# Interleaved matmul orders, more PSUM banks and split evictions in a two-sequence transformer layer

## What was changed

The layer-norm input gets two buffers, and the transposed one keeps one. The first projections run over the 16 row blocks outermost, with all five output pieces inside. The rope query stage uses both halves of `psA` without waiting for the tile before, its scratch is bf16, and its weights are loaded by GpSimd with a cast. The head preparation rotates over six banks instead of two. The head output is evicted in four parts as they finish. In the scores, the output projection and the last product the order of the matmuls changes. In the last stage the normalized input has two buffers, and ScalarE evicts the transposes. The factor build is emitted behind the rope weight loads; its start condition stays.

```diff
-        xs = rsb("xs", [128, D], F32)
+        xs = [rsb(f"xs{i}", [128, D], F32) for i in range(2)]
...
-        rope1 = rsb("rope1", [128, 1024], F32)
-        rope2 = rsb("rope2", [128, 1024], F32)
+        rope1 = rsb("rope1", [128, 1024], BF16)
+        rope2 = rsb("rope2", [128, 1024], BF16)
...
-            for ci, (off, wdt) in enumerate([(1024, 512), (1536, 64)]):
-                for kb in range(16):
...
+            for kb in range(16):
+                for cci in range(5):
+                    if cci < 3:
+                        dst, do, wdt, woff = psA, cci * 512, 512, cci * 512
+                    elif cci == 3:
+                        dst, do, wdt, woff = psB, 1024, 512, 1536
+                    else:
+                        dst, do, wdt, woff = psB, 1536, 64, 2048
...
-            for cci in range(3):
-                for kb in range(16):
-                    E("tensor", lambda e, ti=ti, kb=kb, cci=cci: e.matmul(
-                        out=psA[:, cci * 512:(cci + 1) * 512],
...
         for kb in range(12):
-            E("sync", lambda e, kb=kb: e.dma_start(
+            E("gpsimd", lambda e, kb=kb: e.dma_start(
                 out=rope1[:].rearrange("p (h j) -> p h j", j=DR), in_=pe_cols(kb)),
...
-            if tt == 0:
+            if tt < 2:
                 bw += slot_marks["A"]
             else:
-                bw.append((c_bpe_ev, c_bpe_ev.n))
-            for cci in range(2):
-                for kb in range(12):
+                bw.append((c_bpe_ev, bpe_ev_at[tt - 2]))
+            for kb in range(12):
+                for cci in range(2):
...
-            last = {0: None, 1: None}
+            banks = [(psA, 0), (psA, 512), (psA, 1024), (psA, 1536),
+                     (psB, 1024), (psB, 1536)]
+            last = {i: None for i in range(6)}
             for i, (g, extra) in enumerate(groups):
-                bsel = i % 2
-                boff = 1024 + 512 * bsel
+                bsel = i % 6
+                bps, boff = banks[bsel]
...
                         rhs=KnT[hb][:, q0:q0 + wd], start=True, stop=False),
                       waits=(w0 if first else []))
                     first = False
+                for (q0, wd) in _chunks(0, krange):
                     E("tensor", lambda e, hb=hb, qt=qt, q0=q0, wd=wd, ps=ps: e.matmul(
...
+                            avw += [m for m in prep_psA if m]
...
-                      waits=avw,
-                      inc=(c_av if q0 + wd == S else None))
+                      waits=avw, inc=c_av)
+                    if kt == min(NT - 1, (q0 + wd - 1) // 128):
+                        qc = q0 // 512
+                        E("scalar", lambda e, h=h, qc=qc: e.activation(
+                            out=ot_stage[h % 2][:, qc * 512:(qc + 1) * 512],
+                            in_=psA[:, qc * 512:(qc + 1) * 512], func=AF.Copy),
...
-            E("scalar", lambda e, h=h: e.activation(
-                out=ot_stage[h % 2][:], in_=psA[:, :], func=AF.Copy),
-              waits=ow, inc=c_ot_ev)
...
-            for cci in range(4):
-                for hh in range(NH):
+            for hh in range(NH):
+                for cci in range(4):
...
-        ln2_bf = rsb("ln2_bf", [128, D], BF16)
+        ln2_bf = [rsb(f"ln2bf{i}", [128, D], BF16) for i in range(2)]
...
-                E("vector", lambda e, g=g, gs=gs, bi=bi, ps=ps: e.tensor_copy(
-                    out=ln2T[bi][:, g * 512:(g + 1) * 512], in_=ps[:, gs:gs + 512]),
+                E("scalar", lambda e, g=g, gs=gs, bi=bi, ps=ps: e.activation(
+                    out=ln2T[bi][:, g * 512:(g + 1) * 512], in_=ps[:, gs:gs + 512],
+                    func=AF.Copy),
...
-                for kb in range(16):
+            for kb in range(16):
+                for cci in range(4):
```

More of the change, by code:

```diff
@@ L86, in build_nc @@
 def build_nc():
-    nc = bass.Bass("TRN2", target_bir_lowering=False)
+    nc = bass.Bass("TRN2", target_bir_lowering=False,
+                   dynamic_dma_scratch_size=16384)
     x_in = nc.dram_tensor("x", [NSEQ, S, D], F32, kind="ExternalInput")
@@ L141, in build_nc @@
     c_bias = ch("bias")
-    c_x = ch("xload")
+    c_x = [ch("xload0"), ch("xload1")]
     c_lnv = ch("lnv")
@@ L241, in _emit_seq @@
         open_right()
-        xs = rsb("xs", [128, D], F32)
+        xs = [rsb(f"xs{i}", [128, D], F32) for i in range(2)]
         ln1_bf = rsb("ln1_bf", [128, D], BF16)
-        ln1T = [rsb(f"ln1T{i}", [128, D], BF16) for i in range(2)]
+        _l1t = rsb("ln1T", [128, D], BF16)
+        ln1T = [_l1t, _l1t]
         qa_n = rsb("qa_n", [128, QL], BF16)
         ckv_n = rsb("ckv_n", [128, KVL], BF16)
-        rope1 = rsb("rope1", [128, 1024], F32)
-        rope2 = rsb("rope2", [128, 1024], F32)
+        rope1 = rsb("rope1", [128, 1024], BF16)
+        rope2 = rsb("rope2", [128, 1024], BF16)
         cos_t = rsb("cos_t", [128, NT * DR], F32)
@@ L283, in _emit_seq @@
         wa_done = c_wa.n
-        if sq == 0:
-            emit_f_build()
         ln1_base = c_ln1.n
@@ L290, in _emit_seq @@
             ti = tt % 2
[L291 to L300, removed]
+            xw = list(gate) if tt == 0 else ([] if tt == 1 else [(c_ln1, ln1_base + tt - 1)])
+            E("sync", lambda e, sq=sq, tt=tt, ti=ti: e.dma_start(
+                out=xs[ti][:], in_=x_in[sq, tt * 128:(tt + 1) * 128, :]),
+              waits=xw, inc=c_x[ti], inc_amt=16)
+            E("vector", lambda e, ti=ti: e.reduce_sum(
+                out=stat1[:, 0:1], in_=xs[ti][:], axis=AX.X, negate=True),
+              waits=[(c_x[ti], c_x[ti].n)], inc=c_lnv)
+            E("scalar", lambda e, ti=ti: e.activation(
+                out=ptpool[:, 0:D], in_=xs[ti][:], func=AF.Square, accum_out=stat1[:, 1:2]),
+              waits=[(c_x[ti], c_x[ti].n)] + ([(c_av, c_av.n)] if (sq > 0 and tt == 0) else []),
               inc=c_sc)
@@ L324, in _emit_seq @@
                 ([(c_trL, c_trL.n)] if tt > 0 or sq > 0 else [])
-            E("scalar", lambda e: e.activation(
-                out=ln1_bf[:], in_=xs[:], func=AF.Identity,
+            E("scalar", lambda e, ti=ti: e.activation(
+                out=ln1_bf[:], in_=xs[ti][:], func=AF.Identity,
                 bias=stat1[:, 6:7], scale=stat1[:, 5:6]),
@@ L348, in _emit_seq @@
                     out=ln1T[ti][:, g * 512:(g + 1) * 512], in_=psB[:, gs:gs + 512]),
-                  waits=[(c_trL, c_trL.n)], inc=c_trL_ev)
+                  waits=[(c_trL, c_trL.n), (c_qa, c_qa.n), (c_ckv, c_ckv.n)],
+                  inc=c_trL_ev)
             cw = [(c_trL_ev, c_trL_ev.n), (c_wa, wa_done)]
@@ L357, in _emit_seq @@
                 cw.append((c_ckv_ev, c_ckv_ev.n))
-            for ci, (off, wdt) in enumerate([(1024, 512), (1536, 64)]):
-                for kb in range(16):
-                    E("tensor", lambda e, ti=ti, kb=kb, off=off, wdt=wdt: e.matmul(
-                        out=psB[:, off:off + wdt],
+            qw = [(c_trL_ev, c_trL_ev.n)]
+            if sq == 0 and tt == 0:
+                pass
+            elif tt == 0:
+                qw += slot_marks["A"]
+            else:
+                qw.append((c_qa_ev, c_qa_ev.n))
+            for kb in range(16):
[4 more added lines that the diff above has]
+                        dst, do, wdt, woff = psB, 1024, 512, 1536
+                    else:
+                        dst, do, wdt, woff = psB, 1536, 64, 2048
+                    E("tensor", lambda e, ti=ti, kb=kb, dst=dst, do=do, wdt=wdt, woff=woff: e.matmul(
+                        out=dst[:, do:do + wdt],
                         lhsT=ln1T[ti][:, kb * 128:(kb + 1) * 128],
-                        rhs=wa_bf[:, kb * 2112 + 1536 + (off - 1024):kb * 2112 + 1536 + (off - 1024) + wdt],
+                        rhs=wa_bf[:, kb * 2112 + woff:kb * 2112 + woff + wdt],
                         start=(kb == 0), stop=(kb == 15)),
-                      waits=(cw if (ci == 0 and kb == 0) else []),
-                      inc=(c_ckv if kb == 15 else None))
+                      waits=((qw + cw) if (cci == 0 and kb == 0) else []),
+                      inc=((c_qa if cci == 2 else (c_ckv if cci == 4 else None))
+                           if kb == 15 else None))
             E("scalar", lambda e: e.activation(
@@ L485, in _emit_seq @@
               waits=[(c_wpe, c_wpe.n)], inc=c_wpef)
+        if sq == 0:
+            emit_f_build()
+        bpe_ev_at = {}
         for tt in range(NT):
@@ L500, in _emit_seq @@
                       waits=(bw if (cci == 0 and kb == 0) else []),
-                      inc=(c_bpe if kb == 11 else None))
+                      inc=(c_bpe if (kb == 11 and cci == 1) else None))
             pe = psA[:, base:base + 1024].rearrange("p (h j) -> p h j", j=DR)
@@ L505, in _emit_seq @@
             sin_hi = sinn_t[:, tt * DR + 32:(tt + 1) * DR].unsqueeze(1).broadcast_to([128, NH, 32])
-            rw = [(c_bpe, c_bpe.n)]
+            rw = [(c_bpe, c_bpe.n), (c_bpe_ev, c_bpe_ev.n)]
             if tt >= 2:
@@ L520, in _emit_seq @@
```

(82 more changed lines are left out.)

## The computation

```python
x = L0_attn_hidden_states                       # (16, 2048, 2048) f32
x = x + attn(layernorm(x), ...)
x = x + ffn(layernorm(x), factors, bias)

def attn(h):                                    # 16 heads, D_NOPE 128, D_ROPE 64, D_V 128
    q = rmsnorm(h @ Wqa, q_a_ln_w) @ Wqb        # 2048 -> 1536 -> 16 * 192
    ckv = h @ Wkva                              # 2048 -> 512 + 64
    kv = rmsnorm(ckv[..., :512], kv_a_ln_w) @ Wkvb
    # the 64 rope columns of q and k are rotated; k's are shared by the heads
    p = softmax(causal(q @ k.T * 192 ** -0.5))
    return (p @ v).reshape(...) @ Wo

def ffn(h):                                     # 8 factors of 2048 x 2048
    return einsum('btd,rde->bte', h, factors) / sqrt(8) + bias
```

## Where the time went without the edit

| what | value |
|---|---|
| median of 5 runs | 8494.93 us (8324.47 to 8600.38) |
| the profiled execution's own time | 8234.77 us |
| its span on the slowest core | 8233.2 us |
| TensorE matmuls busy | 4777.3 us (58%) |
| VectorE busy | 2136.7 us (26%) |
| ScalarE busy | 2239.0 us (27%) |
| mean granted TensorE clock, all cores | 0.716 to 0.718 |
| chain that ended last | PE 38%, ACT 20%, DVE 20%, issue 9%, DMA 9% |

### Its profile

One profiled execution on the slowest core, in us unless ns is written; L12 is line 12 of the kernel. 1 busy time (PEld: TensorE's weight loads), 2 busy tenths in 40 slices (PEclk: granted clock), 3 DMA queues, 4 the chain that ended last, 5 costly groups with the idle time before them and its releaser, 6 DMA issues.

```text
span 8233.2 us, 65980 instructions; the slowest of 8 cores (8188.2 to 8233.2 us)
## 1 busy us (share of the span) xinstructions
PE 4777.3 (58%) x19923; PEld 1834.3 (22%) x20288; DVE 2136.7 (26%) x4465; ACT 2239.0 (27%) x4345; POOL 182.1 (2%) x276
## 2 busy tenths in 40 slices
PE   3554655655656565766635545566565656639556
PEld 1221211211212111322212212212121221214222
DVE  2332323223222232221123313232322323213111
ACT  1220233333333433110012202434334343321000
POOL 0000000000000000000000000000000000000000
PEclk8776766766767666877767766767676676759777
DMA  3001266666300001531130010000000000033211
GB/s 74 31 26 45 55 136 134 133 137 134 76 17 15 17 11 39 161 128 54 59 83 31 31 42 25 20 11 15 17 15 17 14 18 11 11 88 142 107 62 56
DMA packets 288225, 472.89 MB, mean 57 GB/s; under 512 B 138257, under 2 KB 224401, under 8 KB 251025
## 3 DMA queue, kind: packets, MB, share of 16 engines
q0 software_dynamic: 39168, 193.48, 12.1%
q1 hardware_dynamic: 234898, 216.44, 8.6%
q10 hardware_dynamic: 13824, 58.73, 1.8%
HBM read 401.75 MB, written 100.66 MB: 61 GB/s over the span
## 4 chain that ended last, share of the span: by engine, by line
PE 38%; ACT 20%; DVE 20%; issue 9%; DMA 9%; another core or an unknown queue 2%; DVEq 1%; SPq 1%; ACTq 1%; POOL 0%; POOLq 0%
DVE stat L740 8%; ACT ptpool L743 8%; PE psB L610 5%; ACT ptpool L814 5%; PE psA L406 4%; PE psA L1023 3%; PE psB L1023 3%; DMA stage_w_u<-wkvb 3%; PE psA L834 3%; PE psA L495 3%; PE psA L899 3%; PE psB L899 3%; PE psB L798 3%; DMA r1f_u<-r_s 2%
## 5 line engine op out<-in xcount | busy, mean ns | idle before, releaser
L814 ACT ACTIVATE ptpool<-psB 128x512 bf16<-128x512 f32 (+3 forms) x1280 | 655.3, 532 | 798.4 <-PE psB L803 775.3
L725 PE MATMUL psA<-KnT_u,QnT_u 128*128 128x512 bf16 (+2 forms) x640 | 328.9, 514 | 774.7 <-ACT ptpool L743 706.5
L834 PE MATMUL psA<-ptpool,Vh_u 128*128 128x512 bf16 (+3 forms) x1250 | 386.6, 355 | 303.3 <-DVE ptpool L821 216.4
L725 PE MATMUL psB<-KnT_u,QnT_u 128*128 128x512 bf16 (+1 forms) x606 | 336.4, 555 | 326.5 <-ACT ptpool L743 326.5
L743 ACT ACTIVATE ptpool<-psB,stat 128x256 bf16<-128x256 f32 (+7 forms) x256 | 312.5, 1221 | 688.1 <-DVE stat L740 688.1
L798 PE MATMUL psB<-QnT_u,KnT_u 128*128 128x512 bf16 (+1 forms) x1214 | 415.2, 354 | 92.1 <-ACT ptpool L814 68.5
L803 PE MATMUL psB<-QpeTa_u,kpeT_aug 66*128 66x512 bf16 (+3 forms) x1280 | 458.2, 358 | 8.4 <-issue 5.2
L743 ACT ACTIVATE ptpool<-psA,stat 128x128 bf16<-128x128 f32 (+7 forms) x256 | 284.6, 1112 | 603.5 <-DVE stat L740 603.5
L754 DVE TENSOR_TENSOR stat<-stat 128x1 f32<-128x1 f32 x512 | 81.4, 159 | 1326.5 <-ACT stat L748 1326.5
L610 PE MATMUL psB<-qa_nT,wqbnh_u 128*128 128x512 bf16 x1504 | 391.7, 423 | 43.6 <-ACT wkvbvh_u L591 36.9
L821 DVE TENSOR_TENSOR ptpool<-ptpool,maskT 128x128 bf16<-128x128 bf16 x512 | 115.4, 225 | 1145.9 <-ACT ptpool L814 1145.9
(11 more groups left out here) (128 smaller groups left out, 5532.2 us busy)
## 6 DMA issues: line engine op xcount, KB each, us to landing
acc_f<-fac POOLq DMA_DIRECT2D x128, 1024.0 KB, 8.2
xs_u<-x SPq DMA_DIRECT2D x32, 1024.0 KB, 4.8
xre_u<-x SPq DMA_DIRECT2D x32, 1024.0 KB, 5.8
r_s<-r1sb_u ACTq DMA_DIRECT2D x32, 1024.0 KB, 4.3
r1f_u<-r_s SPq DMA_DIRECT2D x32, 1024.0 KB, 6.8
out<-outsb_u SPq DMA_DIRECT2D x32, 1024.0 KB, 4.8
stage_w_u<-wqb SPq DMA_DIRECT2D x32, 768.0 KB, 4.9
stage_w_u<-wkvb SPq DMA_DIRECT2D x64, 256.0 KB, 3.0
```

The lines of the kernel that those rows point to most:

```text
L725: E("tensor", lambda e, hb=hb, qt=qt, q0=q0, wd=wd, ps=ps: e.matmul(out=ps[:, q0:q0 + wd], lhsT=QnT[hb][:, qt * 128:(qt + 1) * 128], rhs=K ...
L814: E("scalar", lambda e, q0=q0, wd=wd, boff=boff, pto=pto: e.activation(out=ptpool[:, pto + q0:pto + q0 + wd], in_=psB[:, boff:boff + wd], ...
L834: E("tensor", lambda e, hb=hb, kt=kt, q0=q0, wd=wd, pto=pto: e.matmul(out=psA[:, q0:q0 + wd], lhsT=Vh[hb][:, kt * 128:(kt + 1) * 128], rhs ...
```

## Measured

Change in run time: -2.4%.

The changed kernel took 8215.04 us (median of 6 runs, 8054.84 to 8544.84) beside 8419.96 us for the kernel before (10 runs). The ratio is 0.9757, with a 95% interval of 0.9648 to 0.9867: the change makes the kernel faster, and whether by more than 2% stays open. The profiled execution took 8066.72 us with a span of 8065.2 us, 168.0 us less than the 8233.2 us before.

The account below looks back on a forecast made before the run. It took most of the span to be sixteen heads per sequence, VectorE and ScalarE alternating behind each score tile, unchanged. Edge terms were summed to about -130 to -180 us on 8494.93 us, giving 8335 us, range 8180 to 8480.

Parts of the forecast that it names:

- -155: Rope queries: two slots end TensorE's 4.00 us wait over 32 tiles (128 us), faster back-to-back matmuls add some 30.
- -65: Head preparation: six banks stop the last four groups waiting for VectorE, about 2 us in each of 32 preparations.
- -40: Head output: evicting by quarters leaves about 0.6 of 1.88 us at the end, over 32 heads.
- +55: First projections: merging moves the small square, about 1.7 us with logarithm and exponential, behind the last matmul, no longer hidden.
- +50 to +100: Rope weight loads: 24 loads by GpSimd with a cast cost an estimated 2 to 4 us more apiece.
- some 30: Rope queries: us saved by back-to-back matmuls near 0.24 us instead of 0.28.
- The new order of the score chunks: Heads' scores: reordering removes no instruction on VectorE or ScalarE, so it counts as nothing.
- The way to a slower kernel: Rope weight loads: at 20 us per GpSimd load instead of five, 24 cost 360 us; kernel ends near 8640 us.
- The last product's new order: Last product: reordering its matmuls removes no instruction on VectorE or ScalarE, so it counts as nothing.
- The second input buffer and the second normalized buffer: Layer-norm buffers: counted as nothing, since what follows still waits in each queue's order.

## Afterwards

### Why the prediction was right, and where its terms and its sum were off

The main cause of the gain is one wait in the stage that computes the rope queries. There TensorE fills the two halves of `psA` in turn, 24 matmuls a tile, and before each tile it waited 4.00 us for VectorE to finish the tile before, though that one lay in the other half. With the wait moved to the tile two before, the stage fell from 202.8 and 202.0 us to 108.6 and 108.8 us in the two sequences, 187.4 us together, more than the 168.0 us by which the whole span fell. This is shown both ways. With that wait alone put back, the changed kernel took 0.999 of the time before (0.9914 to 1.0066). With that wait alone moved in the kernel before, it took 0.9816 (0.9717 to 0.9914), and its spans of 8009.0 to 8048.0 us on cores 4 to 7 are no longer than the changed kernel's 8033.9 to 8065.2 there. Everything else in the change, gains and costs, sums to +19.4 us.

- **The forecast and its sum.** The forecast of 8335 us was a fall of 160 us, or a ratio of 0.981, on the 8494.93 us known then; measured were 8215.04 us, a ratio of 0.9757 (0.9648 to 0.9867), and 168.0 us off the span. The mechanism that carries it was forecast rightly, but part of the closeness is luck. The prediction's own terms (-155, -65, -40, +55 and +50 to +100) add up to -105 to -155 us, not to the -130 to -180 that it states, and the errors of the terms have opposite signs.
- **"About -155" for the rope queries** was the right mechanism, too small by 32 us. The idle time came as counted: in the second sequence it fell from 84.60 to 22.52 us, 62.08 us where 64 a sequence were forecast. The term that was mis-sized is the speed of the matmuls, "some 30". It took 0.28 us from one tile and 0.24 from seven matmuls. The two pages, before and then after, have this group at 232.4 and 168.8 us, a gain of 63.6; over the 768 matmuls of two sequences (16 have no record before) that is 0.30 and 0.22 us each:

```profile
L495 PE MATMUL psA<-wqbpe_bf,qa_nT 128*128 128x512 bf16 x752 | 232.4, 478 | 267.1 <-ACT wqbpe_bf L482 143.4
```

```profile
L498 PE MATMUL psA<-wqbpe_bf,qa_nT 128*128 128x512 bf16 x768 | 168.8, 383 | 161.6 <-ACT wqbpe_bf L482 161.6
```

Taking away the wait also took away slow matmuls: before, 129 to 132 of a sequence's 384 start over 0.40 us after the one before within a tile (cores 0 and 5), after 5 or 6, and the stage's granted clock rose from 0.77 to 0.89.

- **The heads, "-65" for preparing the next head in six banks and "-40" for evicting the output by quarters,** came to -97.0 together. By the averages, the preparation gave 2.2 to 2.5 us a head, a little more than the 2 counted, and the part with the eviction 0.6 to 1.0 us where 1.28 were counted. Three of the four parts now run inside the product with the values, on the same ScalarE that the exponentials need; that this is the reason for the difference isn't shown. With the old banks and the single eviction put back, the head stages returned to 2424.9 to 2438.5 and 2376.7 to 2387.0 us, as before.
- **The new order of the score chunks, counted as nothing,** was counted rightly: with it kept and the heads' edges put back, the heads' gain was gone. TensorE itself did get through the score matmuls sooner. Where a matmul of 128 weight rows and one of 64 used to take turns, those of 512 columns started 0.52 to 0.54 us apart; where two of a kind follow each other now, 0.38 to 0.43. But a head's scores took about 80 us in all kernels, since the row maximum and the exponential take turns, and what TensorE saved became idle time.
- **"+55" for merging the first projections** was too small; the stage grew by 84.0 us, over both sequences. The prediction counted only the small square that the merged loop moves behind the last matmul, at 1.7 us a tile. That part is right in kind and came to less: from the start of the last matmul to the queries' norm it went from 2.97 to 4.05 us a tile, 35 us over 32 tiles. What it left out is that the matmuls themselves, the same 80, take longer: 15.6 us a tile before and 16.5 to 16.6 after, on the cores whose records are complete. Of the gaps between their starts, 9.1 to 9.5 a tile are longer than 0.40 us instead of 6.0 to 6.3, so some three matmuls more ran at the lower clock. Before, most tiles had 6 such gaps; after, the number swings between 5 and 12 from tile to tile, and why isn't shown. The last half microsecond lies between the transposes and the first matmul, where the copies and the first matmul wait for more semaphores than before. With the old loop put back, the tile went from 36.8 us to between 34.6 and 34.8, beside 34.2 before the change.
- **"+50 to +100" for loading the rope weights by GpSimd** was too large: +18.2. The 2 to 4 us more a load that the prediction allowed rested on no row. A load occupies GpSimd for 1.14 to 1.16 us, and the step from one scaling of the weights to the next went from 5.86 us on average to 6.66. The way to a slower kernel that the prediction named, 20 us a load, had no row behind it either.
- **The last product's new order, counted as nothing,** missed 12.2 us. Its eight bias matmuls now stand in front of all others, at the start of the tile.

Two of the six that stood later in the kernel before, and then one tile of the kernel after:

```profile
3648.55 0.39 PE L1013 MATMUL psB<-bias_hl,ones 1*128 1x512 bf16 x1
...
3648.78 0.37 PE L1018 MATMUL psB<-bias_hl,ones 1*128 1x512 bf16 x1
```

```profile
3579.61 0.58 PE L1028 MATMUL psA<-bias_hl,ones 1*128 1x512 bf16 x1 [1.05 <-ACT ln2T_u L1015]
...
3579.99 0.63 PE L1033 MATMUL psA<-bias_hl,ones 1*128 1x512 bf16 x1
...
3582.55 0.63 PE L1033 MATMUL psA<-bias_hl,ones 1*128 1x512 bf16 x1
...
3583.11 16.64 PE L1039 MATMUL psA<-f_bf_u,ln2T_u 128*128 128x512 bf16 x64
```

They start 0.43 us apart, 3.50 us from the first to the first wide one, a matmul with the summed factors; before, six of them started 0.23 us apart. That they are slow would cost nothing if the wide matmuls were the quicker for it, but they aren't: 9.0 wide ones a tile start over 0.37 us before the next in the kernel before (core 0), and 9.2 in the kernel after (core 5). So the slow stretch grew by the six that moved, about 1.3 us a tile. Part of it comes back, because a change between a bias matmul and a wide one costs about 0.09 us and there are six fewer, and because ScalarE evicts two transposes in 1.09 us where VectorE took 1.29. This reading is from the two traces only; no run put that order back.

The second input buffer and the second normalized buffer were right to leave out of the sum. In the last stage ScalarE still waited 954.5 us for the residual's loads (1045.2 before), because on SyncE's list each load stands behind the store of the tile before. In the first projections ScalarE began the square of the next input right behind its own previous instruction already in the kernel before, so there was no wait for the load to take away.

### What to carry to other kernels

Look for a producer that waits for a consumer of a buffer that has a second slot; here one semaphore value was worth the whole result, and it was in a stage of 5% of the span that the page's shares don't show. Merging loops that share an operand can take away work that used to hide an engine's small steps. A new order of the same matmuls can also lengthen the slow stretch after a pause, from 6 slow starts to 9 a tile in the merged loop. Compare stages, not pages: a net of -168 us was -187 in the rope queries, -97 in the heads, +84 in the first projections, +18 in the rope weight loads and +12 in the last product.

### What the runs showed of the hardware

- In the last product of the kernel after, TensorE sat idle for 12.47 us and did 16 transposes, and then its matmuls of 512 columns start 0.427 us apart at a granted clock of 0.50, the level of 1.2 GHz (3579.6 to 3587.0 us), and later in the tile 0.216 us apart at 0.96 (3587.5 to 3599.5 us). In the output projection 64 took 13.81 us, 0.216 us each, with all 8 cores at work. The Trainium skill, on the page "TensorE: Matmul & The Clock Gate", section "Wait — 56ns, not 53.3ns?", gives 426.7 and 215.7 ns for 512 columns at the two levels; the traces agree.
- A bias matmul with a single row of weights takes as long as one with 128: 0.43 us from start to start at the lower level.
- A change in the number of weight rows from one matmul to the next costs time: in the last product the starts of a bias matmul of one row and a wide one of 128 rows are 0.31 us apart at the higher level, in either order, beside 0.22 us between two wide ones.
- Loading 64-column pieces through GpSimd with a cast to bf16 landed in a median of 4.7 us, beside 4.6 us for the same pieces as f32 through SyncE; each occupied GpSimd for 1.14 to 1.16 us, and the step from load to load grew from 5.86 to 6.66 us on average.
